# Loading each image tile with four DMAs, a quarter of every partition's row each

### Which function is being tuned?

```python
pooled = x.reshape(128, 12, 14, 16, 14, 16).sum(axis=(3, 5))
h = einsum('bcij,ce->bije', pooled, channel_weights).reshape(128, 196, 192)
h = h + attention(layernorm(h), proj_w, proj_b)      # 64 queries, 132 keys
x2 = layernorm(h)                                    # top 2 of 8 experts by a gate, and a shared one
y = sum over e of cw[:, e] * ((silu(x2 @ w1[e].T) * (x2 @ w3[e].T)) @ w2[e].T)
z = (silu(x2 @ sw1.T) * (x2 @ sw3.T)) @ sw2.T
out = h + y + z                                      # (128, 196, 192) float32
```

### What does the change do?

Each tile is loaded by four DMAs instead of one, each with 896 float32 (3584 bytes) of every partition's row. All four count on the slot's semaphore, and the engines wait for all of them, so the values waited for are four times as large.

```diff
+PIECES = 4
+PIECE = ROW // PIECES
...
     def landed(self, t):
-        v = 16 * ((self.off * TILES + t) // SLOTS + 1)
-        return v if self.k is None else self.k * (16 * 2 * TILES // SLOTS) + v
+        v = 16 * PIECES * ((self.off * TILES + t) // SLOTS + 1)
+        return v if self.k is None else self.k * (16 * PIECES * 2 * TILES // SLOTS) + v
...
+            def load_pieces(slot, num, t):
+                for q in range(PIECES):
+                    at = slice(PIECE * q, PIECE * q + PIECE)
+                    sp.dma_start(xt[:, slot, at], xv[num, t // HALF, t % HALF, :, :, at]).then_inc(x_in[slot], 16)
...
             for t in range(SLOTS):
-                sp.dma_start(xt[:, t, :], xv[0, t // HALF, t % HALF]).then_inc(x_in[t], 16)
+                load_pieces(t, 0, t)
...
-                sp.dma_start(xt[:, slot, :], xv[g.num(), t // HALF, t % HALF]).then_inc(x_in[slot], 16)
+                load_pieces(slot, g.num(), t)
```

### Where does the old version spend its time?

The page is one execution under the profiler, slowest core; times in us unless marked ns, Lnnn a source line. Parts: engine busy times, 40 slices in busy tenths (PEclk is TensorE's granted clock), DMA queues, the critical chain, the costliest instruction groups (busy, mean ns, idle before and its releaser), DMA issues.

```text
span 2012.1 us, 31811 instructions
## 1 busy us (share of the span) xinstructions
PE 1664.4 (83%) x9798; PEld 1269.1 (63%) x9798; DVE 1245.5 (62%) x2360; ACT 904.3 (45%) x2999; POOL 653.7 (32%) x735
## 2 busy tenths in 40 slices
PE   1430454699989998999889998999899989999998
PEld 1110342477667866786667766786677768877876
DVE  4453445576767667856757675856775675367355
ACT  1222333346644665365625664466546653533122
POOL 3222422353435343633344343524353432000000
PEclk9965565799999999999999999998999999999999
DMA  9999999888889788888978889878897980000000
GB/s 215 220 211 220 213 213 206 182 182 190 200 208 198 179 196 200 194 188 184 205 166 180 197 191 207 191 178 191 205 199 172 218 198 23 14 10 25 8 18 24
DMA packets 55455, 333.14 MB, mean 166 GB/s; under 512 B 4237, under 2 KB 33666, under 8 KB 33774
## 3 DMA queue, kind: packets, MB, share of 16 engines
q1 hardware_dynamic: 55062, 330.51, 73.2%
q10 hardware_dynamic: 216, 0.50, 0.1%
HBM read 311.10 MB, written 19.27 MB: 164 GB/s over the span
## 4 chain that ended last, share of the span: by engine, by line
PE 27%; issue 24%; DMA 21%; POOL 12%; DVE 7%; SPq 4%; ACT 3%; POOLq 0%; DVEq 0%; ACTq 0%
DMA xt<-in_x 21%; PE bank L1369 11%; PE bank L1217 7%; POOL kh_sum L556 6%; POOL kh_sum L551 4%; SPq L463 3%; PE bank L1391 3%; DVE pooled L766 3%; PE bank L1396 2%; ACT xt L626 1%; POOL row_sum L562 1%; PE bank L1312 1%; DVE ffn L1122 1%; POOL stat L568 1%; PE bank L1324 1%
## 5 line engine op out<-in xcount | busy, mean ns | idle before, releaser
L1369 PE MATMUL bank<-W2T,ffn 128*128 128x192 f32 (+1 forms) x3600 | 699.3, 333 | 15.7 <-DVE stage L1104 11.0
L1369 PEld LDWEIGHTS bank<-W2T,ffn 128*128 128x128 f32 (+1 forms) x3600 | 604.8, 191 | 72.8 <-DVE stage L1104 13.6
L556 POOL TENSOR_TENSOR kh_sum<-xt 128x768 f32<-128x768 f32 (+2 forms) x168 | 247.1, 1471 | 973.2 <-DMA xt<-in_x 966.8
L1122 DVE TENSOR_TENSOR ffn<-bank,ffn 128x512 f32<-128x512 f32 (+1 forms) x448 | 278.1, 621 | 386.2 <-PE bank L1217 166.5
L626 ACT ACTIVATE xt<-xt 128x256 f32<-128x256 f32 x776 | 313.1, 409 | 358.6 <-DMA xt<-in_x 358.4
L728 ACT ACTIVATE ffn<-bank 128x512 f32<-128x512 f32 (+1 forms) x504 | 273.3, 545 | 332.3 <-PE bank L1391 163.2
L766 DVE TENSOR_REDUCE pooled<-xt 128x1 f32<-128x256 f32 (+2 forms) x168 | 233.6, 1390 | 153.3 <-DMA xt<-in_x 152.3
L1132 DVE TENSOR_TENSOR ffn<-bank,ffn 128x512 f32<-128x512 f32 (+1 forms) x448 | 279.4, 624 | 40.4 <-DVE ffn L1122 33.3
L1391 PE MATMUL bank<-tokT,Wx 126*128 126x512 bf16 (+1 forms) x720 | 252.9, 355 | 20.6 <-ACT ffn L728 16.7
L551 POOL TENSOR_TENSOR kh_sum<-kh_sum 128x384 f32<-128x384 f32 (+2 forms) x336 | 231.1, 688 | 26.3
L1396 PE MATMUL bank<-cwT,sel 128*128 128x512 bf16 (+1 forms) x448 | 164.6, 367 | 25.8 <-DVE ffn L1132 24.9
(11 more groups left out here) (253 smaller groups left out, 2164.6 us busy)
## 6 DMA issues: line engine op xcount, KB each, us to landing
xt<-in_x SPq DMA_DIRECT2D x168, 1792.0 KB, 13.9
out<-stage SPq DMA_DIRECT2D x192, 96.0 KB
ffn<-in_L_ffn_w SPq DMA_DIRECT2D x2, 768.0 KB
attw<-in_L_ffn_w SPq DMA_DIRECT2D x1, 512.0 KB
Wx<-tokT ACTq DMA_DIRECT2D x9, 54.2 KB
out<-stage SPq DMA_DIRECT2D x8, 48.0 KB
attw<-in_L_ffn_w SPq DMA_DIRECT2D x1, 256.0 KB
ffn<-in_L_ffn_sw SPq DMA_DIRECT2D x2, 96.0 KB
```

The source lines that it names most:

```text
L556: nc.gpsimd.tensor_tensor(out=kh, in0=src[:, 0:8, :], in1=src[:, 8:16, :], op=ALU.add).then_inc(pool_read, 1)
L1122: v.tensor_tensor(out=gated[p][:, 0:n], in0=h_ps(step, 1)[:, 0:n], in1=silu[p][:, 0:n], op=ALU.mult).then_inc(gated_done, 1)
L1369: last = mm(o, h[step % HR][:, 128 * t:128 * t + m], W2T[:, e, :], start=(e == 0 and query and t % 2 == 0), stop=(e == NE), skip_group_che ...
```

### How long did it take before?

| | before |
|---|---|
| time, median of 2 runs | 2014.17 us (2013.2 to 2015.14) |
| profiled execution: its span | 2012.1 us |
| PE busy | 1664.4 us, 83% |
| DVE, ACT, POOL busy | 62%, 45%, 32% |
| queue of SyncE: packets, MB, share of 16 engines | 55062, 330.51, 73.2% |

### What was expected?

It took the 16 DMA engines to bind the first 370 us and PE later. Savings of 60, 40 and 20 us gave 2014 - 120 = 1894 us, range 1825 to 2025; faster by over 2% had chance 0.68.

### Faster or slower?

Faster: a run takes 3.0% less time than it did.

| | before | four DMAs of quarter rows |
|---|---|---|
| time, median of 2 runs | 2014.17 us | 1953.72 us (1951.89 to 1955.56) |
| ratio, 95% interval | | 0.970 [0.968, 0.973] |
| profiled execution: its span | 2012.1 us | 1950.2 us |
| packets of SyncE's queue, share of 16 engines | 55062, 73.2% | 127638, 69.3% |

A forecast was written before the change was run, and what follows sets the result against it.

The forecast's parts named there:

- The loads bind the first 370 us: Start of the kernel, loads alone: the 16 DMA engines bind, share 1.01 at 220 GB/s, 8.3 us a tile.
- The reduction at 361.68 us: Last such reduction in the chain, taken to fit about 350 us for the 42 tiles of groups 0 and 1.
- The bytes stay and the issues of SyncE hide: Tile loads: same bytes in 3584-byte packets; SyncE issues 4 x 0.544 = 2.2 us a tile, less than its transfer.
- The rate with 3584-byte packets would be 300 to 380 GB/s, 5 to 6 us a tile: Tile loads: short packets are not dearer and long ones look slow, so quarters should run faster than 220 GB/s.
- the weights' loads, 289 GB/s at a full share: While weights come in, packets of 512 and 768 bytes move 324 / 1.12 = 289 GB/s, against 220 with long packets.
- its rival: Tile loads: about 2035 us, up to 2060 if late tiles stall PE; chances: within 2% 0.24, slower by over 2% 0.08.
- The rival's first half: Tile loads: the rate belongs to reads of these images and not to the packet's length; no chance of its own.
- its second half: Tile loads: some 15 ns fixed per packet, so a tile costs 0.4 us more per engine, 5%; no chance of its own.
- 60 us from the first group's tiles: Group 0's 21 tiles, where loads act alone, save about 3 us each, 60 us.
- 40 from the second's: Group 1's 21 tiles, mixed with attention work that is itself a chain, save 2 us each, 40 us.
- 20 from the loop behind them: From 400 us on PE idles about 6%, some 70 us; late tiles are a part of it, 20 us.

### Why the prediction had the side right, twice the gain, and the wrong cause

Predicted: 1894 us, a gain of 120. Measured: 1953.72 us, a gain of 60. The forecast rested on these steps:

- **The loads bind the first 370 us.** Right for this change. The engines' share is 0.96 to 1.01 up to 350 us before, and 0.94 to 1.04 up to 300 us after. A 14,336-byte packet took 1040 ns before and a 3584-byte one 236 ns after, so a tile went from 8 x 1.040 = 8.3 us of an engine to 32 x 0.236 = 7.6, and the first 40 tiles ended 33 us earlier, about what 40 x 0.7 = 28 us would have. (The reduction at 361.68 us, which the prediction took for the end of 42 tiles, is the 40th tile's; the 42nd's stands at 383.51.)
- **The bytes stay and the issues of SyncE hide.** Right: an issue has a median of 540 ns, and with eight a tile the kernel was faster still (1932.56 us).
- **The rate with 3584-byte packets would be 300 to 380 GB/s, 5 to 6 us a tile.** This step failed. It was read off the weights' loads, 289 GB/s at a full share, as if those were quick for being short. Measured were 220 to 266 GB/s in the first 300 us, 7.6 us of an engine a tile. So the side came out right for another reason than the one given, which was luck. The weights' packets differ from the tiles' in more than length, which the prediction only granted to its rival ("the rate belongs to reads of these images"). The rival's first half was nearer to the truth than the forecast's reason; its second half, that each shorter packet would then cost some 15 ns and the kernel come out slower, was not. In loads alone of 128 rows in one dimension, 14 transfers took 65.73 us in 3584-byte packets and 63.09 in whole rows, (65.73 - 63.09) / 14 / 24 = 8 ns for each of an engine's 24 further packets, and on the image tiles the shorter packets won time on balance.
- **The terms, 60 us from the first group's tiles, 40 from the second's, 20 from the loop behind them.** Measured 18.8, 14.2 and 27.3 us. The first two are too large chiefly for the rate: a run that left out one quarter of each tile's bytes, at 5.7 us a tile, took 1897.17 us, where the sum had said 1894 for 5 to 6 us. But only the total fits. Its terms measured 49.1, 26.5 and 29.7 us. The first two were still too large, since the engines' share there fell to 0.74 between 150 and 200 us, so that other waits bound in part, and the third was too small. The 126 tiles in the loop cost 126 x 0.7 = 88 us less of the engines with the change, of which only 27 us came out; before it PE was busy 94% in the window of 500 to 750 us, which leaves little to win.

**The main cause** of the 60 us is that the change eases a load whose form holds the engines back, so that a tile took 7.6 us of them instead of 8.3. The length of a packet is not slow by itself. The source of a tile has the form 16 images by 8 rows (a row is what one partition gets, 14,336 bytes), and in this form the engines run at half their rate with whole rows. Loads alone, 128 whole rows a transfer, moved 211 GB/s in this form whatever the distance of the blocks, from one row left out between them to blocks 36 channels apart (211 to 220), and 407 GB/s as 128 rows in one dimension. Within the slow form shorter packets, in more DMAs, win back a part: 226 GB/s in halves, 242 in quarters, 261 in eighths. Within the fast form shorter packets lose: 407, 391 and 337 GB/s at 14,336, 3584 and 896 bytes. With the same bytes in the fast form (the sums then belong to other places) the kernel took 1878.33 us with one DMA a tile and 1883.42 us with four. So the change has nothing to give without the slow form. Whether in the slow form the shorter packets do it or the larger number of DMAs is not settled. With three of the four quarters loaded a packet took 237 ns, with all four 236, which leans to the length.

What holds the engines up in the slow form was not shown, only how it goes with their number: with 4 images by 8 rows four engines worked at 26.5 GB/s each, with 8 images eight worked at 120 / 8 = 15.0, with 16 images sixteen at 211 / 16 = 13.2. One reading fits this. The Trainium skill, "DMA: Bandwidth & Descriptors", section "Why a DMA increments its semaphore by 16 and not by 1", says that their number comes from the slowest dimension of both sides; the shares of 0.25 and 0.49 agree. The Trainium skill, "SBUF — State Buffer", section "Door 1: The DMA port swizzle", gives one port to partitions 0-3 with 32-35, another to 4-7 with 36-39, and so on; no run here shows the ports. Suppose that each engine takes one block's 8 partitions. Then engines 0 and 4 would write the same ports at the same time, and so would 1 and 5 and the other such pairs, but with four engines nobody would meet. Suppose too that with 128 rows in one dimension each engine keeps to one port of its own. That would give full rate at four engines and half at eight and sixteen, as measured, roughly for eight. Which engine wrote which partition is in no trace here, so this is a reading that fits and was not shown. Not shown either is why shorter packets ease it (by the same reading an engine would leave a port after four packets of 3584 bytes, 14 KB, instead of four whole rows, 57 KB), or why the changed kernel's rate goes from 266 to 220 GB/s between 50-100 and 100-150 us.

### What carries over to other kernels?

Where the DMA engines are busy all the time at an odd rate (here 13.8 GB/s each), ask how the transfer's outer dimensions deal the rows to the engines before its size is tuned: a kernel with loads alone and a few stages, each with another form of the same bytes, shows it in one run. A rate read from other transfers of the same kernel carries over only if their form is the same. And a faster load pays in full only where loads alone bind: here 0.7 us a tile came out in full over the first 40 tiles, 33 us, and about a third of its 88 us in the loop, while 2.6 us a tile (with a quarter of the bytes left out) gave 76 us of 40 x 2.6 = 104 over the first 40.

### What did the runs show of the hardware?

- Loads of 1.835 MB each from HBM to SBUF (the on-chip memory), issued from SyncE, two in flight: 407 GB/s as 128 rows of 14,336 bytes, 211 GB/s as 16 blocks of 8 such rows, with the engines' share 0.97 and 0.98. A share near 1 does not mean that the engines run at their best.
- In the fast form packets of 3584 bytes cost 4% of the rate (391 GB/s), packets of 896 bytes 17% (337 GB/s).
- SyncE took a median of 544 ns to issue the load of a whole tile in the slow form (the kernel before) and 333 ns in the fast form.
- 128 rows that touch and 128 rows 100,352 bytes apart run alike, 405 and 407 GB/s.
- From SBUF to SBUF, whole rows went at 293 GB/s, slower than from HBM.
- A source of 4 blocks by 8 rows occupied 4 engines (their share was 0.25): four such DMAs for a tile instead of one made the kernel 1.72 times as slow.
